# Half of the gathers of two neighbour sums moved from TensorE to GpSimd's indirect DMA

## The chip, the cores and the metric

The kernel runs on one core of one Trainium2 chip. The metric is the device time of one execution in microseconds, lower is better. The two runs of the kernel before took 7957.36 and 7962.47 us, median 7959.91.

## The reference, cut to what matters

A graph of 3125 nodes with 48 features and 103125 edges (50000 random ones in both directions and one loop a node), sorted by destination, goes through four pre-norm layers. The first is GraphSAGE with two neighbour means, and these two sums are what the change touches:

```python
def _sage_mean(x, src, dst, W_self, W_neigh, b, n_nodes):
    deg = jax.ops.segment_sum(jnp.ones((src.shape[0],), x.dtype), dst, num_segments=n_nodes)
    agg = jax.ops.segment_sum(x[src], dst, num_segments=n_nodes)
    h_neigh = agg / jnp.maximum(deg, 1.0)[:, None]
    return x @ W_self + h_neigh @ W_neigh + b

h = jax.nn.relu(_sage_mean(features, src, dst, W_self1, W_neigh1, b1, n))
out = _sage_mean(h, src, dst, W_self2, W_neigh2, b2, n)
```

Three more layers follow: a relational sum, a gated sum with layer norm, and a softmax-weighted sum. Their code is the same before and after.

## The kernel before, in words

The program is a chain of phases, with a barrier of all engines at the end of each. `setup_phase`, `count_phase`, `sort_phase` and `keys_phase` bring the edges into an order of chunks of 128 edges. The 128 edges of a chunk have their destinations in one tile of 128 nodes, and each half (64 edges) has its sources in one tile. There are 1134 chunks (`SLOTS`), padded ones included. For every edge slot SBUF holds its meta data in `s.edge` (`SLOTS` x 8 values a partition): the lane of source and destination, and the field `REL`, which is source node times 8 plus edge type. A table in DRAM has for each unit of 3 chunks a row of 12 words: words 0 to 7 say from which tiles the halves of the chunks gather, and words 8 to 11 at which place in PSUM the chunks of the unit two before are added.

Then `neighbour_sums` (line 854) runs as `sum1`, a `sage_phase` with small dense products, `neighbour_sums` again as `sum2`, and the second `sage_phase`. `relation_phase`, `relation_sums` (whose GpSimd fetches rows of a table by indirect DMA at line 1429), `max_phase` and two `weighted_sums` with their join phases come after.

In `neighbour_sums` the node features lie in `s.xp` as three bf16 parts of 49 columns each, 147 together (`WIDE`), for 25 tiles of 128 nodes; the 49th column is the one that counts. The loop has 63 turns (`TURNS`) of 18 chunks, which are 6 units of 3 chunks (`UN`), or two halves h of 9 chunks. Within a turn:

- SP (lines 870 to 875) brings the source lanes of 9 chunks as one row, broadcast to all partitions, into `keys[h]`, once `hot_t[h]` of before is built.
- VectorE (lines 940 to 951) builds one-hots: `hot_t[h]` (edge source lane against partition, two blocks q of 64 columns, line 945), which takes rows out of a node tile, and `hot_d[h]` (edge against destination lane, 9 operations at line 949), which adds rows into a node tile.
- TensorE's `gather` (line 879) loads the unit's table row of 12 words into registers by `load_row`, waits for `hot_t` (first unit of a half only) and for the free `rows` buffer, and does 6 matmuls (line 887): for 3 chunks and 2 blocks, one-hot times the tile of `xp` that a register names, into PSUM.
- ScalarE (line 930) casts the 441 columns from PSUM to `msg[b]` as bf16.
- TensorE's `add` (line 890) waits for `hot_d` (first unit of a half only) and for `msg`, and does 6 matmuls, lines 898 and 900, into `acc`, at places that registers name.

TensorE's order is written out by hand in `turn`: at each slot u it gathers unit u + 2, then adds unit u. `rows` and `msg` have three buffers. In the last turn the slots u = 4 and 5 gather nothing: they load a table row of 12 words and add. GpSimd has no program in this phase.

```python
for u in range(6):
    if final and u > 3:
        load_row(s, pe, i * 6 + (u + 2))
    else:
        gather(i, (u + 2) // 6, (u + 2) % 6)
    add(i, u)
```

Names used below: an "adding slot" is one in which TensorE adds without a gather; "head of a sum" is what lies between the phase's start and the first gather.

## Time and profile before

| what | us |
|---|---|
| two runs of the kernel | 7957.36 and 7962.47, median 7959.91 |
| the profiled execution, device time | 7940.28 |
| its span (first to last instruction) | 7938.5 |
| TensorE busy with matmuls | 4851.7 (61%) |
| TensorE busy loading weights | 3522.4 (44%) |
| VectorE busy | 3921.8 (49%) |
| ScalarE busy | 2074.7 (26%) |
| GpSimd busy | 2656.4 (33%) |

The span is measured on one profiled execution, whose own device time stands beside it; the median comes from other runs. Busy shares are means over the whole program, in which phases follow one another, so a share says little about one phase. The trace gives, for each instruction, its line, its start and length and what ended the idle time of its engine before it; "issue" there is idle time in which the engine waited for nothing that the profile shows. An engine name with a q (PEldq, SPq) marks what its sequencer does: register loads, register arithmetic, the issue of a DMA.

### The profile page before, as it was taken

What the parts mean: (1) busy time and instruction counts of PE and PEld (TensorE: products, weight loads), DVE (VectorE), ACT (ScalarE), POOL (GpSimd) and SP (SyncE); (2) the same over time, 40 slices, a digit from 0 to 9 for tenths busy, and PEclk for the clock granted to TensorE, in tenths of its full rate; (3) what the DMA queues carried; (4) which work ended last, traced back from release to release, by engine and by line L of the source; (5) the groups of instructions that cost most, each with busy time, mean ns of one, the idle gap of its engine ahead of it and who ended that gap; (6) DMA issues with size and microseconds to landing.
All of it is one profiled execution on the core that took longest, in us unless ns stands there. A gap on an engine that the chain in (4) does not pass through costs nothing. (4 is left out here: it accounts for less than half of the span.)

```text
span 7938.5 us, 148009 instructions
## 1 busy us (share of the span) xinstructions
PE 4851.7 (61%) x31049; PEld 3522.4 (44%) x31055; DVE 3921.8 (49%) x13804; ACT 2074.7 (26%) x6254; POOL 2656.4 (33%) x3473
## 2 busy tenths in 40 slices
PE   2777772666665666666666666544666666566665
PEld 1454541444444444444555555433444444344443
DVE  6444441222222222222677787756566666655555
ACT  0222220111111111111455555432222222222222
POOL 0677772000000000000677777643333333222222
PEclk9655565555555555555555555555555555555555
DMA  7111118111110111110566666795111111011110
GB/s 186 38 39 38 38 39 48 33 34 34 33 34 26 34 34 34 33 34 21 133 150 152 150 154 150 134 101 77 53 52 52 52 52 52 29 33 33 34 33 28
DMA packets 712894, 500.23 MB, mean 63 GB/s; under 512 B 438088, under 2 KB 623889, under 8 KB 712721
## 3 DMA queue, kind: packets, MB, share of 16 engines
q1 hardware_dynamic: 582354, 444.58, 21.0%
q0 software_dynamic: 62464, 51.45, 5.5%
q10 hardware_dynamic: 68036, 3.70, 1.0%
q8 instruction: 22, 0.36, 0.0%
q14 instruction: 18, 0.15, 0.0%
HBM read 407.93 MB, written 91.12 MB: 63 GB/s over the span
## 5 line engine op out<-in xcount | busy, mean ns | idle before, releaser
L1429 POOL DMA_INDIRECT rels_rows<-table_r,rels_stage x1134 | 1142.2, 1007 | 3038.6 <-ACT rels_stage L1476 2704.2
L887 PE MATMUL sum_rows<-xp,sum_hot_t 128*128 x4536 | 745.2, 303 | 829.8 <-issue 820.8
L949 DVE TENSOR_SCALAR sum_hot_d<-iota_b,edge 128x128 bf16<-128x128 bf16 x2268 | 397.5, 249 | 1498.1 <-PE sum_acc L900 1498.1
L887 PEld LDWEIGHTS sum_rows<-xp,sum_hot_t 128*128 128x128 bf16 x4536 | 471.7, 104 | 1042.4 <-issue 919.5
L1022 PE MATMUL sum_acc<-sum_msg,sum_hot_e 128*128 128x98 bf16 x3402 | 872.4, 260 | 13.9 <-issue 5.9
L747 POOL DMA_INDIRECT sorted<-sort_edge,sort_at x816 | 782.8, 959 | 279.9 <-issue 246.5
L930 ACT CAST sum_msg<-sum_rows 128x441 bf16<-128x441 f32 x756 | 400.9, 530 | 1818.7 <-PE sum_rows L887 1818.7
L1452 PE MATMUL rels_acc<-rels_scaled,rels_hot_d 128*128 128x48 f32 x2268 | 527.7, 416 | 488.4 <-ACT rels_scaled L1488 457.8
L1024 PE MATMUL sum_acc<-sum_msg,sum_hot_e 128*128 128x49 bf16 x3402 | 747.8, 220 | 0.0
L1452 PEld LDWEIGHTS rels_acc<-rels_scaled,rels_hot_d 128*128 128x128 f32 x2268 | 498.0, 329 | 518.2 <-issue 518.2
L1010 PE MATMUL sum_rows<-xp,sum_hot_t 128*128 x2268 | 373.5, 303 | 418.2 <-DVE sum_full L1146 258.5
L1497 ACT ACTIVATE rels_gate_out<-rels_gate,rels_shift,rels_coef 128x48 f32<-128x48 f32 x1134 | 381.3, 415 | 811.0 <-DVE rels_shift L1539 785.8
L898 PE MATMUL sum_acc<-sum_msg,sum_hot_d 128*128 128x98 bf16 x2268 | 583.4, 260 | 11.2 <-issue 3.2
L1058 ACT COPY sum_low<-sum_rows 128x147 f32<-128x147 f32 x756 | 212.4, 281 | 1279.8 <-PE sum_rows L1010 1195.5
L900 PE MATMUL sum_acc<-sum_msg,sum_hot_d 128*128 128x49 bf16 x2268 | 498.5, 220 | 0.0
L1088 POOL TENSOR_TENSOR sum_full<-sum_full,sum_near 128x144 f32<-128x144 f32 x378 | 187.6, 496 | 881.0 <-DVE sum_near L1144 875.3
L1010 PE MATMUL sum_rows<-dp,sum_hot_t 128*128 x1134 | 220.7, 303 | 418.8 <-issue 215.9
L1010 PEld LDWEIGHTS sum_rows<-xp,sum_hot_t 128*128 128x128 bf16 x2268 | 235.8, 104 | 525.7 <-issue 463.2
L1444 PE MATMUL rels_pq<-p,rels_hot_s_t 128*128 x2268 | 449.7, 261 | 0.0
L1090 POOL TENSOR_TENSOR sum_full<-sum_full,ex 128x147 f32<-128x147 f32 x378 | 169.3, 448 | 826.4 <-DVE sum_full L1146 826.3
L1022 PEld LDWEIGHTS sum_acc<-sum_msg,sum_hot_e 128*128 128x128 bf16 x3402 | 353.8, 104 | 183.7 <-issue 64.5
L1128 DVE TENSOR_TENSOR sum_hot_e<-iota,edge 64x1152 bf16<-64x1152 f32 x252 | 354.4, 1406 | 163.4 <-PE sum_acc L1024 160.6
(339 smaller groups left out, 8393.5 us busy)
## 6 DMA issues: line engine op xcount, KB each, us to landing
sum_keys<-lane_row SPq DMA_DIRECT2D x504, 288.0 KB
rels_weights<-weight_row SPq DMA_DIRECT2D x189, 384.0 KB
rels_keys_s<-lane_row SPq DMA_DIRECT2D x189, 192.0 KB
rels_keys_d<-lane_row SPq DMA_DIRECT2D x189, 192.0 KB
sorted<-sentinel SPq DMA_DIRECT2D x9, 3528.0 KB
gates<-rels_gate_out SPq DMA_DIRECT2D x189, 147.0 KB
sum_full<-gates SPq DMA_DIRECT2D x378, 73.5 KB
rels_gate<-sorted SPq DMA_DIRECT2D x189, 144.0 KB
```

The source lines that it names most:

```text
L747: pool.indirect_dma_start(d.sorted1, bass.IndirectOffsetOnAxis(ap=at[h][:, u:u + 1], axis=0), edge[h][:, u, :], None).then_inc(s_sent[h], 16)
L887: last = pe.matmul(rows[b][:, c * WIDE:(c + 1) * WIDE], hot_t[h][q][:, b * UN + c, :], s.xp[:, bass.ds(tile_at(s, pe, c * Q + q), 1), :], ...
L898: pe.matmul(acc[:, bass.ds(place, PITCH)], hot_d[h][:, b * UN + c, :], msg[b][:, c, 0:PITCH], start=False, stop=False, skip_group_check=True)
L900: last = pe.matmul(acc[:, bass.ds(place + F1, F1)], hot_d[h][:, b * UN + c, :], msg[b][:, c, PITCH:WIDE], start=False, stop=False, skip_gr ...
L930: act.copy(msg[b][:, :, :], rows[b][:, 0:UN * WIDE].rearrange("p (c w) -> p c w", w=WIDE)).then_inc(s_msg, 1)
L949: last = dve.tensor_scalar(hot_d[h][:, c, :], s.iota_b[:, :], s.edge[:, bass.ds(i * TURN + (h * HALF + c), 1), LANE_D], None, ALU.is_equal)
L1010: last = pe.matmul(rows[b][:, c * WIDE:(c + 1) * WIDE], hot_t[h][q][:, b * UN + c, :], nodes, start=q == 0, stop=q == PARTS - 1)
L1022: pe.matmul(acc[:, bass.ds(place, PITCH)], hot_e[h][q][:, b * UN + c, :], msg[u][:, c, 0:PITCH], start=False, stop=False, skip_group_check ...
L1024: last = pe.matmul(acc[:, bass.ds(place + F1, F1)], hot_e[h][q][:, b * UN + c, :], msg[u][:, c, PITCH:WIDE], start=False, stop=False, skip ...
L1429: pool.indirect_dma_start(rows[h][:, u, :], None, d.table_r, bass.IndirectOffsetOnAxis(ap=stage[h][:, u:u + 1], axis=0)).then_inc(s_rows[h ...
L1444: last = pe.matmul(place(GDIM + 1, PQ), hot_s_t[q][h][:, c, :], s.p3[:, bass.ds(tile_at(s, pe, c // UN * ROW + c % UN * Q + q), 1), :], st ...
L1452: last = pe.matmul(acc[:, bass.ds(tile_at(s, pe, c // UN * ROW + BLOCK_WORDS + c % UN), 1), 0:F], hot_d[h][:, c, :], scaled[h][:, c, :], s ...
```

## The change

In both neighbour sums the units u = 1, 3 and 5 of a turn are no longer gathered by TensorE. The node parts `xp` are written to DRAM as `xp_rows` (3200 rows of 147 bf16 values, 294 bytes) at the head of each sum, ahead of the table. VectorE makes the source node numbers of all slots (`source`, the field `REL` shifted right by 3). For each odd unit ScalarE copies three columns of it to `stage[j]`, and GpSimd issues three indirect DMAs, one a chunk, that bring 128 rows each into `brought[j]`; TensorE's add of this unit then reads `brought[j]` instead of `msg`. For an odd unit TensorE loads only the 4 words of the table row that name the places. The even units go as before, with `rows` and `msg` in the order j = u // 2 and a wait for `hot_t` ahead of each gather.

```diff
@@ -851,7 +851,16 @@
 PLACE_MAX = (BANKS - 1) * 512 + (PER_BANK - 1) * PITCH
 
 
+def load_places(s, pe, row):
+
+    pe.reg_load(s.unit_regs[BLOCK_WORDS:ROW], s.table[0:1, bass.ds(row * ROW + BLOCK_WORDS, CHUNK_WORDS)])
+
+
+HANDS = 3
+
+
 def neighbour_sums(nc, s, d, name):
+
 
     with Phase(nc) as ctx:
         sb = lambda n, shape, dt=F32: ctx.enter_context(nc.sbuf_tensor(f"{name}_{n}", shape, dt))
@@ -859,14 +868,21 @@
         keys = [sb(f"keys{h}", [P, HALF * P], BF16) for h in range(2)]
         hot_t = [[sb(f"hot_t{h}{q}", [P, HALF, P], BF16) for q in range(Q)] for h in range(2)]
         hot_d = [sb(f"hot_d{h}", [P, HALF, P], BF16) for h in range(2)]
-        msg = [sb(f"msg{b}", [P, UN, WIDE], BF16) for b in range(3)]
+        msg = [sb(f"msg{j}", [P, UN, WIDE], BF16) for j in range(HANDS)]
+        brought = [sb(f"brought{j}", [P, UN, WIDE], BF16) for j in range(HANDS)]
+        stage = [sb(f"stage{j}", [P, UN], I32) for j in range(HANDS)]
+        source = sb("source", [P, SLOTS], I32)
         acc = ctx.enter_context(nc.psum_tensor(f"{name}_acc", [P, BANKS * 512], F32))
-        rows = [ctx.enter_context(nc.psum_tensor(f"{name}_rows{b}", [P, 512], F32)) for b in range(3)]
+        rows = [ctx.enter_context(nc.psum_tensor(f"{name}_rows{j}", [P, 512], F32)) for j in range(HANDS)]
         s_keys = [sem(f"keys{h}") for h in range(2)]
-        s_hot_t, s_hot_d, s_rows, s_msg, s_added, s_sum, s_step, s_tab = (sem(n) for n in ("hot_t", "hot_d", "rows", "msg", "added", "sum", "step", "tab"))
+        s_staged = [sem(f"staged{j}") for j in range(HANDS)]
+        s_brought = [sem(f"brought{j}") for j in range(HANDS)]
+        s_hot_t, s_hot_d, s_rows, s_msg, s_added, s_sum, s_step, s_tab, s_nodes, s_source, s_go = (
+            sem(n) for n in ("hot_t", "hot_d", "rows", "msg", "added", "sum", "step", "tab", "nodes", "source", "go"))
         with nc.Block() as block:
             @block.sync
             def _(sp):
+                sp.dma_start(node_rows(d.xp_rows, 0, P, 0, TILES), s.xp[:, :, :]).then_inc(s_nodes, 16)
                 bring_table(sp, s, d.tab_sum, s_tab)
                 with sp.Fori(0, TURNS) as i:
                     for h in range(2):
@@ -874,46 +890,60 @@
                         first = i * (TURN * P) + h * (HALF * P)
                         sp.dma_start(keys[h][:, :], row_of(d.lane_rows[0][bass.ds(first, HALF * P)]).broadcast_to([P, HALF * P])).then_inc(s_keys[h], 16)
 
+            @block.gpsimd
+            def _(pool):
+                pool.wait_ge(s_nodes, 16)
+                pool.sem_inc(s_go, 1)
+                with pool.Fori(0, TURNS) as i:
+                    for j in range(HANDS):
+                        pool.wait_ge(s_staged[j], i + 1)
+                        pool.sem_inc(s_go, 1)
+                        for c in range(UN):
+                            pool.indirect_dma_start(brought[j][:, c, :], None, d.xp_rows,
+                                                    bass.IndirectOffsetOnAxis(ap=stage[j][:, c:c + 1], axis=0)).then_inc(s_brought[j], 16)
+
             @block.tensor
             def _(pe):
                 def gather(i, ahead, u):
-                    b, h = u % 3, u // 3
+                    j, b, h = u // 2, u % 3, u // 3
                     load_row(s, pe, i * 6 + (ahead * 6 + u))
-                    if b == 0:
-                        pe.wait_ge(s_hot_t, i * 2 + (ahead * 2 + h + 3))
-                    pe.wait_ge(s_msg, i * 6 + (ahead * 6 + u + 1))
+                    pe.wait_ge(s_hot_t, i * 2 + (ahead * 2 + h + 3))
+                    pe.wait_ge(s_msg, i * 3 + (ahead * 3 + j + 1))
                     for c in range(UN):
                         for q in range(Q):
-                            last = pe.matmul(rows[b][:, c * WIDE:(c + 1) * WIDE], hot_t[h][q][:, b * UN + c, :],
+                            last = pe.matmul(rows[j][:, c * WIDE:(c + 1) * WIDE], hot_t[h][q][:, b * UN + c, :],
                                              s.xp[:, bass.ds(tile_at(s, pe, c * Q + q), 1), :], start=q == 0, stop=q == Q - 1)
                     last.then_inc(s_rows, 1)
 
                 def add(i, u):
-                    b, h = u % 3, u // 3
+                    j, b, h = u // 2, u % 3, u // 3
                     if b == 0:
                         pe.wait_ge(s_hot_d, i * 2 + (h + 1))
-                    pe.wait_ge(s_msg, i * 6 + (u + 4))
+                    if u % 2:
+                        pe.wait_ge(s_brought[j], i * (16 * UN) + 16 * UN)
+                    else:
+                        pe.wait_ge(s_msg, i * 3 + (j + 4))
+                    given = brought[j] if u % 2 else msg[j]
                     for c in range(UN):
                         place = place_at(s, pe, BLOCK_WORDS + c)
-                        pe.matmul(acc[:, bass.ds(place, PITCH)], hot_d[h][:, b * UN + c, :], msg[b][:, c, 0:PITCH],
+                        pe.matmul(acc[:, bass.ds(place, PITCH)], hot_d[h][:, b * UN + c, :], given[:, c, 0:PITCH],
                                   start=False, stop=False, skip_group_check=True)
-                        last = pe.matmul(acc[:, bass.ds(place + F1, F1)], hot_d[h][:, b * UN + c, :], msg[b][:, c, PITCH:WIDE],
+                        last = pe.matmul(acc[:, bass.ds(place + F1, F1)], hot_d[h][:, b * UN + c, :], given[:, c, PITCH:WIDE],
                                          start=False, stop=False, skip_group_check=True)
                     last.then_inc(s_added, 1)
 
                 def turn(i, final):
                     for u in range(6):
-                        if final and u > 3:
-                            load_row(s, pe, i * 6 + (u + 2))
+                        if u % 2 or (final and u > 3):
+                            load_places(s, pe, i * 6 + (u + 2))
                         else:
                             gather(i, (u + 2) // 6, (u + 2) % 6)
                         add(i, u)
                 pe.sem_inc(s_added, 6)
-                pe.sem_inc(s_rows, 6)
+                pe.sem_inc(s_rows, 3)
                 open_sums(pe, s, acc)
                 pe.wait_ge(s_tab, 16)
                 gather(0, 0, 0)
-                gather(0, 0, 1)
                 with pe.Fori(0, TURNS - 1) as i:
                     turn(i, False)
                 turn(TURNS - 1, True)
@@ -921,18 +951,33 @@
 
             @block.scalar
             def _(act):
+                def stage_rows(i, ahead, j):
+                    act.wait_ge(s_added, i * 6 + (ahead * 6 + 2 * j + 2))
+                    act.copy(stage[j][:, :], source[:, bass.ds(i * TURN + (ahead * TURN + (2 * j + 1) * UN), UN)]).then_inc(s_staged[j], 1)
+
+                def turn(i, final):
+                    for j in range(HANDS):
+                        act.wait_ge(s_rows, i * 3 + (j + 4))
+                        act.wait_ge(s_added, i * 6 + (2 * j + 1))
+                        act.copy(msg[j][:, :, :], rows[j][:, 0:UN * WIDE].rearrange("p (c w) -> p c w", w=WIDE)).then_inc(s_msg, 1)
+                        if j == 0:
+                            stage_rows(i, 0, 2)
+                        elif not final:
+                            stage_rows(i, 1, j - 1)
                 act.sem_inc(s_msg, 3)
-                with act.Fori(0, TURNS) as i:
-                    for u in range(6):
-                        b = u % 3
-                        act.wait_ge(s_rows, i * 6 + (u + 7))
-                        act.wait_ge(s_added, i * 6 + (u + 4))
-                        act.copy(msg[b][:, :, :], rows[b][:, 0:UN * WIDE].rearrange("p (c w) -> p c w", w=WIDE)).then_inc(s_msg, 1)
+                act.wait_ge(s_source, 1)
+                stage_rows(0, 0, 0)
+                stage_rows(0, 0, 1)
+                with act.Fori(0, TURNS - 1) as i:
+                    turn(i, False)
+                turn(TURNS - 1, True)
 
             @block.vector
             def _(dve):
                 dve.sem_inc(s_hot_t, 2)
                 steps = Steps(dve, s_step)
+                steps.done(dve.tensor_copy(source[:, :], s.edge[:, :, REL]))
+                dve.tensor_scalar(source[:, :], source[:, :], 3, None, ALU.logical_shift_right).then_inc(s_source, 1)
                 for h in range(2):
                     for q in range(Q):
                         last = dve.memset(hot_t[h][q][:, :, :], 0.0)
@@ -940,7 +985,7 @@
                 with dve.Fori(0, TURNS) as i:
                     for h in range(2):
                         dve.wait_ge(s_keys[h], i * 16 + 16)
-                        dve.wait_ge(s_rows, i * 6 + (h * 3 + 3))
+                        dve.wait_ge(s_rows, i * 3 + (h + 2))
                         for q in range(Q):
                             last = dve.tensor_scalar(block_of(hot_t[h][q][:, :, :], q), block_of(chunked(keys[h]), q), s.lane[:, 0:1], None, ALU.is_equal)
                         last.then_inc(s_hot_t, 1)
@@ -1735,6 +1780,7 @@
         dram = lambda n, shape, dt=F32: nc.dram_tensor(n, shape, dt).ap()
         d.table_r = dram("table_r", (NODES * RELS, F))
         d.sorted1 = dram("sorted1", (ROWS + PADS, EDGE))
+        d.xp_rows = dram("xp_rows", (NODES, WIDE), BF16)
         d.gates = dram("gates", (P, SLOTS * F1))
         d.lane_rows = [dram(f"lane_row{n}", (ROWS,), BF16) for n in range(2)]
         d.weight_row = dram("weight_row", (ROWS,))
```

TensorE's program in the first sum's loop. At slot 1 the kernel before has this (a `TENSOR_LOAD` is the load of table words into registers, `ISA` and `REGISTER_ALU` are register work; `sum_rows` is the PSUM buffer of a gather):

```order
L900 MATMUL sum_acc<-sum_msg,sum_hot_d 128x49
L829 ISA
L829 TENSOR_LOAD table
L883 REGISTER_ALU
L834 ISA
L887 MATMUL sum_rows<-xp,sum_hot_t 128x147
L834 ISA
```

After the change the same place has:

```order
L931 MATMUL sum_acc<-sum_msg,sum_hot_d 128x49
L856 ISA
L856 TENSOR_LOAD table
L923 ISA
L839 ISA
L929 MATMUL sum_acc<-sum_brought,sum_hot_d 128x98
L931 ISA
```

The load is followed by the add of `brought` at once; the six gather matmuls with their register work are gone from here, and the value for the wait on `brought` is worked out at line 923.

ScalarE's loop in the first sum had six casts (`sum_msg` from the PSUM rows), here the first two of them:

```order
L925 ISA
L929 REGISTER_ALU
L930 CAST sum_msg<-sum_rows 128x441
L928 REGISTER_ALU
L929 REGISTER_ALU
L930 CAST sum_msg<-sum_rows 128x441
L928 REGISTER_ALU
```

Now each of three casts is followed by a copy of index columns to `stage`:

```order
L971 ISA
L961 ISA
L962 CAST sum_msg<-sum_rows 128x441
L955 REGISTER_ALU
L956 ISA
L956 COPY sum_stage<-sum_source 128x3
L960 REGISTER_ALU
L961 REGISTER_ALU
L962 CAST sum_msg<-sum_rows 128x441
```

Three of the six casts have gone, and three small copies stand between the others.

GpSimd's program after the sort phase, where it had nothing ahead of the relation sum, now has in each sum this loop:

```order
L893 UNCONDITIONAL_BRANCH
L897 UNCONDITIONAL_BRANCH
L897 ISA
L902 DMA sum_brought<-xp_rows,sum_stage 128x147 x9
L897 REGISTER_ALU
L897 COMPARE_AND_BRANCH
```

These are nine DMAs a turn.

## Rows read from the trace of the kernel before

**Rows 1.** The page's first line.
```profile
span 7938.5 us, 148009 instructions
```

**Rows 2.** Windows of sum1 and of the relation sums; columns named in the first line.
```profile
core 0: us, PE busy (x) PEld busy (x) DVE busy (x) ACT busy (x) POOL busy (x), PEclk, DMA share, GB/s
1384.00:2484.00 1100.00, 680.61 (x4524) 470.36 (x4524) 279.56 (x1373) 199.37 (x376) 0.00 (x0) 0.50 0.11 33
...
3825.00:5455.00 1630.00, 998.47 (x5596) 839.68 (x5596) 1203.53 (x3352) 772.49 (x2793) 1129.69 (x1122) 0.50 0.68 140
```

**Rows 3.** Groups in 1500:2300 of sum1; after the bar: busy us, mean ns, idle before.
```profile
L887 PE MATMUL sum_rows<-xp,sum_hot_t 128*128 x1649 | 271.1, 303 | 301.9 <-issue 301.9
...
L949 DVE TENSOR_SCALAR sum_hot_d<-iota_b,edge 128x128 bf16<-128x128 bf16 x819 | 141.9, 249 | 549.8 <-PE sum_acc L900 549.8
...
L945 DVE TENSOR_SCALAR sum_hot_t<-sum_keys,lane 128x576 bf16<-128x576 bf16 x182 | 61.1, 377 | 43.1 <-PE sum_rows L887 43.1
```

**Rows 4.** TensorE in order of time, sum1: start, us, operation, [idle before].
```profile
1384.21 0.99 PE L887 MATMUL sum_rows<-xp,sum_hot_t 128*128 x6 [1.07 <-ACT sum_msg L930]
...
1702.11 1.00 PE L887 MATMUL sum_rows<-xp,sum_hot_t 128*128 x6 [1.13 <-issue]
...
1704.86 0.97 PE L887 MATMUL sum_rows<-xp,sum_hot_t 128*128 x6 [0.97 <-issue]
...
1707.58 1.00 PE L887 MATMUL sum_rows<-xp,sum_hot_t 128*128 x6 [0.94 <-issue]
...
1710.62 1.00 PE L887 MATMUL sum_rows<-xp,sum_hot_t 128*128 x6 [1.14 <-issue]
...
1713.35 0.97 PE L887 MATMUL sum_rows<-xp,sum_hot_t 128*128 x6 [0.94 <-issue]
...
1716.61 0.96 PE L887 MATMUL sum_rows<-xp,sum_hot_t 128*128 x6 [1.47 <-issue]
...
1719.66 0.97 PE L887 MATMUL sum_rows<-xp,sum_hot_t 128*128 x6 [1.17 <-issue]
...
2468.12 0.98 PE L887 MATMUL sum_rows<-xp,sum_hot_t 128*128 x6 [1.06 <-issue]
```

**Rows 5.** TensorE in order of time, the two adding slots that end sum2.
```profile
3627.01 0.26 PE L898 MATMUL sum_acc<-sum_msg,sum_hot_d 128*128 128x98 bf16 x1 [0.81 <-issue]
...
3628.68 0.26 PE L898 MATMUL sum_acc<-sum_msg,sum_hot_d 128*128 128x98 bf16 x1 [0.81 <-issue]
```

**Rows 6.** Line 829, 12 words (sum1), then 24 (relation sums): ns min/median/max.
```profile
L829 PEldq TENSOR_LOAD <-table x343: 844/849/852, 1400.7 to 2397.4; - x172
...
L829 PEldq TENSOR_LOAD <-table x181: 1613/1621/1977, 3831.2 to 5390.5; - x181
```

**Rows 7.** Relation sums' DMAs: page group, ns min/median/max, then order of time.
```profile
L1429 POOL DMA_INDIRECT rels_rows<-table_r,rels_stage x1134 | 1142.2, 1007 | 3038.6 <-ACT rels_stage L1476 2704.2
...
L1429 POOL DMA_INDIRECT rels_rows<-table_r,rels_stage x1134: 938/944/1691, 3808.8 to 5449.7; - x189
...
4708.12 1.26 DVE L1522 TENSOR_SCALAR rels_hot_d<-iota,edge 128x128 f32<-128x128 f32 x6
4708.77 1.06 POOL L1429 DMA_INDIRECT rels_rows<-table_r,rels_stage  x1 [0.30 <-issue]
...
4710.13 1.39 POOL L1429 DMA_INDIRECT rels_rows<-table_r,rels_stage  x1 [0.30 <-issue]
```

**Rows 8.** Order of time: head of sum1, and the output write that ends the program.
```profile
1375.59 7.17 SPq L875 DMA_DIRECT2D sum_keys<-lane_row  x4
...
1379.56 0.67 DVE L945 TENSOR_SCALAR sum_hot_t<-sum_keys,lane 128x576 bf16<-128x576 bf16 x2 [1.91 <-DMA sum_keys<-lane_row]
...
7932.65 2.50 SPq L1650 DMA_DIRECT2D out_dram<-join_y  x1
```

**Rows 9.** Sort's indirect DMAs (page group, landing), and the page's software queue.
```profile
L747 POOL DMA_INDIRECT sorted<-sort_edge,sort_at x816 | 782.8, 959 | 279.9 <-issue 246.5
...
DMA to landing us min/median/max: 2.1/2.2/3.0
...
q0 software_dynamic: 62464, 51.45, 5.5%
```

## The prediction

> **What bounds the kernel now.** I read the page's head first, then the windows by stage, then the groups of one stretch, the order of time of one turn, and last what TensorE's sequencer records. The program is a chain of stages with a barrier after each, so a stage that is shortened gives back its whole gain, and the last chain on the page (the final join only) says nothing about the neighbour sums. The span is 7938.5 us [rows 1]. Each neighbour sum is about 1100 us; in it TensorE is busy 681 us, VectorE 280, ScalarE 199, GpSimd nothing, at a granted clock of 0.50, the 1.2 GHz level [rows 2]. No busy share is near the whole, so the stage is bound by a chain or by issue. The groups say which: the gather's matmuls (L887) have 301.9 us of idle time before them in 800 us, all of it "issue", while VectorE mainly waits for TensorE [rows 3]. TensorE waits for nobody; its own instruction stream sets the time.
>
> The order of time shows the pattern [rows 4]. A turn (18 chunks, 6 units) takes 17.48 us: (2468.12 - 1384.21) / 62. Each unit is a slot: idle gap, 6 gather matmuls, 6 add matmuls. From one gather's start to the next I read 2.75, 2.72, 3.04, 2.73, 3.26 and 3.05 us. The gaps are 1.13, 0.97, 0.94, 1.14, 0.94 and, after the loop's branch, 1.47. So 0.94 to 0.97 is the plain gap, a second wait adds 0.20, and the branch some 0.5. A slot without the gap of the next one is 1.78 us, or 1.89 where the add waits for hot_d as well.
>
> What fills the gap is the load of the unit's table row into registers: TENSOR_LOAD takes 849 ns for 12 words, and 1621 ns in the relation stage for 24 words [rows 6]. That is 64 ns a word and 0.08 us fixed; I take the line through these two points as the law.
>
> **The change, part by part.**
>
> TensorE, units 1, 3 and 5 of a turn: the gather goes, the add stays, and the load is of 4 words. A slot that only adds exists already, at the very end of the stage: 3628.68 - 3627.01 = 1.67 us, 0.81 of it gap, so 0.86 of work [rows 5]; its load was still of 12 words. With 4 words the load should be 0.849 - 8 x 0.064 = 0.33 us, 0.52 less. As the program's order now stands, the gaps become:
> - unit 1: the plain 0.94, one more register instruction (0.07), less 0.52: 0.49
> - unit 3: two waits, 1.14 - 0.52 = 0.62
> - unit 5: 0.94 - 0.52 = 0.42
> - unit 0: 1.47 + 0.20 for the hot_t wait, which now stands before every gather, + 0.03: 1.70
> - unit 2: 1.14 + 0.04 = 1.18; unit 4: 1.14.
>
> The gaps sum to 5.55 us, the three full slots to 1.88 + 1.78 + 1.79 = 5.45, the three adds alone to 3 x 0.86 = 2.58. The turn is 13.6 us instead of 17.48: 3.9 us less, x 63 turns x 2 sums = 489 us. The small register items are estimates from the 0.94 to 0.97 spread; all of them together are under 0.2 us a turn, 25 us. The bounds of this term come from the load, which no row shows at 4 words. If it costs as much as at 12 words, the turn is 15.1 and the gain 300. If on the contrary TensorE were free of all gap in the adding slots, the turn would be 12.05 (less 1.53), just above what GpSimd, below, allows, and the gain 684. I take the line, since two measured sizes lie on it at either side of a factor of two.
>
> The Trainium skill, page "DMA: Bandwidth & Descriptors", section "Latency and other measured facts", gives tensor_load a floor of about 600 ns. The line through the trace's two points has only 0.08 us fixed, so rows and rule part here. By the rule the small load saves 0.25 us and not 0.52, and the time is 100 us longer than mine, an estimate from that page.
>
> GpSimd is idle in both sums, and gets 9 indirect DMAs a turn, 1134 in all. The relation stage runs the same kind: 128 rows from DRAM by one column of indices. There one takes 944 ns in the middle, 1007 ns in the mean, at most 1691, with 0.30 between two [rows 7]. So a turn costs 9 x 1.307 + 0.15 for the loop = 11.9 us, beside a TensorE turn of 13.6. It is hidden with 1.7 us to spare (12%). That is the thinnest cover in the change; each 0.1 us on one DMA above 1.49 us would cost 0.9 us a turn, 113 us in all. The rows are 294 bytes instead of 192, but as many; the scatter of the sort stage, with 224 bytes, takes 959 ns a DMA and lands in 2.2 us, at most 3.0 [rows 9].
>
> The wait for brought rows: the index column of a unit is staged right after that unit's add in the turn before (the third one at the head of its own turn). GpSimd needs 3.9 us for the three DMAs, landing takes 2.2, some 7 us with ScalarE's small copy, and the rows are wanted 12 to 13 us after the staging. Behind a late wait would stand the add, the next gather and with it everything, but the landing would have to take about 8 us first. The software queue took 5.5% of 16 engines' time for all its 51.45 MB [rows 9]; the two sums add 42.7 MB, which at the same time per byte, over 1714 us, is some 21% of the engines beside the keys' 11% [rows 2]. Cost: nothing.
>
> ScalarE gets three copies of 3 columns a turn and loses three of its six casts; it was idle 80% of the stage. It takes its instructions in order, so a cast can now stand behind a copy that waits for an add. The tightest case is the cast of unit 4's rows behind the staging for unit 1; it is free after unit 1's add, when unit 4's gather has not even begun. Cost: nothing.
>
> VectorE does what it did: 141.9 + 61.1 us in 800, 4.4 us a turn [rows 3], 33% of the shorter turn. hot_d of the first half may be rebuilt after unit 2's add and is needed 5.7 us later, for 1.6 us of work. Its two new operations on 1134 columns at the stage's start run while the keys are still on their way. Cost: nothing.
>
> The head of each sum: SP now writes xp to DRAM (3200 pieces of 294 bytes, 0.94 MB) ahead of the table and the keys. Today keys issued at 1375.59 are used at 1379.56 [rows 8], and the first gather follows behind hot_t. The nearest row is the output write of as many pieces of 192 bytes: issued at 7932.65, with the span ending at 7938.5, so under 6 us [rows 8]. I take 7 us more per sum, 14 in all, between 0 (all beside each other) and 20 (engines taken for the whole write, half as long again, and the first brought rows late) each. GpSimd's first three DMAs begin only after this write, but TensorE reaches unit 1's add two gathers later.
>
> **The sum.** The profiled execution is 7940.3 us with a span of 7938.5. 7940.3 - 489 + 14 = 7465. The runs shown have a median of 7959.9, 19.6 above the profiled execution; I carry that over: **7485 us**. About 2%, 159 us, is what a measurement of this kernel can tell from no change: below 7801 is faster, above 8119 slower.
>
> **The rivals.**
>
> A, mine: TensorE bound, small load on the line. 7485, its own range 7400 to 7600.
>
> B, the load does not shrink with its words. For it: no row has fewer than 12 words. Against it: 24 words take nearly twice as long as 12. The adding slots then stay at 1.67 us, the turn is 15.1, and the time 7485 + 1.5 x 126 = 7675. The Trainium skill's floor, told above, would land between A and B, at 7585.
>
> C, GpSimd becomes the bound because VectorE's tensor_scalars hold it up. For it: in the relation stage a DMA beside such operations takes 1.06 and 1.39 us instead of 0.94 [rows 7]. If GpSimd stood still in all of VectorE's 4.4 us, its turn would be 9 x 1.24 + 4.4 + 0.15 = 15.7 us, and the time 7485 + 2.1 x 126 = 7750. Against it: the mean over 1134 is only 1007, 0.06 above the middle, though VectorE was busy 74% of that stage [rows 2], much of it in tensor_scalars. The Trainium skill, "SBUF — State Buffer", section "Who interferes with whom", has this as a full block: while VectorE runs a two-port mode, GpSimd cannot write descriptors. By that rule alone the time is C's; the trace shows the stretch, but a small one.
>
> D, the other side: indirect DMAs of bf16 rows, 147 elements of 2 bytes at odd offsets, are dear in GpSimd. At the largest time seen, 1.69 us, a turn is 9 x 1.99 + 0.15 = 18.1 us, above 17.48, and the time is 7960 + 0.6 x 126 + 14 = 8050. It decides from a mean of 1.61 us on ((17.37 - 0.15) / 9 - 0.30). Against it: 944 ns with 192 bytes and 959 with 224 [rows 7, 9] are hardly different, so bytes do not set it.
>
> **How the numbers follow.** A 0.70, B 0.12, C 0.11, D 0.07. The time is A's. The range reaches down to 7380, where gaps overlap more than I count (turn 12.8), and up to 7690, which takes in B and leaves C and D out. Faster by over 2%: A, B and most of C, 0.90; within 2%: the rest of C and half of D, 0.07; slower: 0.03.
>
> **What would show it.** Right: unit slots of TensorE alternate between about 1.3 to 1.5 us and 2.9 to 3.5 us; TENSOR_LOAD appears with about 0.33 us; idle before the brought adds is "issue"; GpSimd is busy about 1.0 us x 9 in a turn and waits for ScalarE's staging in between; ScalarE waits for TensorE; the later stages keep their lengths. Wrong: TensorE's adds wait for GpSimd's DMA in every turn (C or D, told apart by the mean of one and whether it is longer beside VectorE); a 4-word load near 0.6 or 0.85 us (B); a head of more than 30 us in a sum.

## The result, and the profile after

The changed kernel takes 7537.76 us (two runs, 7535.75 and 7539.78) against 7959.91 before: ratio 0.947, 95% interval 0.9429 to 0.951, 422 us less. I had predicted 7485 in a range of 7380 to 7690. The profiled executions, 7940.28 and 7535.75, differ by 404.5 us; I had given 475 for that difference.

The head of the page after, with its line on the software queue:

```profile
span 7533.7 us, 143337 instructions
...
q0 software_dynamic: 98752, 94.20, 12.7%
```

Over the whole, the software queue takes 12.7% of the 16 engines where it took 5.5% [rows 9]: more than its bytes grew, which is the first sign of what follows.

TensorE in order of time over one turn of sum1 after the change, answering [rows 4]; L914 is the gather, L929 with `sum_brought` the first matmul of an adding slot:

```profile
1700.63 1.00 PE L914 MATMUL sum_rows<-xp,sum_hot_t 128*128 x6 [1.14 <-issue]
...
1703.07 0.26 PE L929 MATMUL sum_acc<-sum_brought,sum_hot_d 128*128 128x98 bf16 x1 [0.66 <-issue]
...
1705.10 0.97 PE L914 MATMUL sum_rows<-xp,sum_hot_t 128*128 x6 [1.18 <-DVE sum_hot_t L990]
...
1707.31 0.26 PE L929 MATMUL sum_acc<-sum_brought,sum_hot_d 128*128 128x98 bf16 x1 [0.44 <-issue]
...
1709.77 0.97 PE L914 MATMUL sum_rows<-xp,sum_hot_t 128*128 x6 [1.58 <-issue]
...
1712.19 0.26 PE L929 MATMUL sum_acc<-sum_brought,sum_hot_d 128*128 128x98 bf16 x1 [0.53 <-issue]
...
1714.18 1.00 PE L914 MATMUL sum_rows<-xp,sum_hot_t 128*128 x6 [1.14 <-issue]
```

From 1700.63 to 1714.18 is a turn of 13.55 us, where 13.58 was worked out. The reader should compare gap by gap. Units 0 to 5 have 1.58, 0.53, 1.14, 0.66, 1.18 and 0.44 us; the working had 1.70, 0.49, 1.18, 0.62, 1.14 and 0.42. The row that names VectorE as releaser has the same gap as its neighbours, so nothing was lost there.

The two rows that decide this, of line 856 (the load of 4 words) and line 902 (GpSimd's DMAs), min/median/max in ns:

```profile
L856 PEldq TENSOR_LOAD <-table x380: 330/333/367, 1398.3 to 3204.6; - x190
```

```profile
L902 POOL DMA_INDIRECT sum_brought<-xp_rows,sum_stage x1134: 942/947/1074, 1393.8 to 3196.6; - x189
```

The load of 4 words takes 333 ns; the line through [rows 6] gave 0.33 us. GpSimd's DMA keeps to 947 ns and never comes near the 1.69 of [rows 7].

So the steady turn is as forecast, and the 70 us must be missing elsewhere. Windows of sum1 after show where to look (columns as in [rows 2]):

```profile
1400.00:2130.00 730.00, 431.92 (x2905) 301.99 (x2905) 245.33 (x1186) 116.86 (x323) 461.42 (x488) 0.50 0.34 68
2140.00:2264.00 124.00, 61.58 (x415) 42.96 (x414) 33.59 (x163) 16.44 (x46) 64.39 (x68) 0.50 0.91 52
```

In the last 124 us of the sum the DMA engines are busy 91% of the time while moving less (52 GB/s against 68), and TensorE does 3.35 matmuls per us instead of 3.98. The software queue, which carries the indirect DMAs, has these rows for 1500:1750 and 2150:2264 (packets, MB, share of 16 engines):

```profile
q0 software_dynamic: 5324, 6.28, 16.4%
```

```profile
q0 software_dynamic: 2013, 2.37, 80.6%
```

At a rate that is lower (21 against 25 KB per us), the indirect DMAs take five times the share of the engines. TensorE's waits for these rows, in 2140:2264 (us in total, times, longest us):

```profile
PE sum_acc L929 <- DMA sum_brought<-xp_rows,sum_stage: 33.0, 23, 2.7
```

By the starts of the gathers, the turns of sum1 are 13.5 to 13.6 up to the 54th, and then 14.23, 16.75, 15.74, 17.28, 15.83, 16.68, 16.60 and 15.22. Sum2 has much the same. These are the padded slots: the 1134 chunks are an upper bound for the graph, and a slot without an edge has `REL` = 0, so all 128 rows of its DMA are row 0.

The head of sum1, answering [rows 8]:

```profile
1379.25 0.40 SPq L885 DMA_DIRECT2D xp_rows<-xp  x1
1379.69 2.99 SPq L825 DMA_DIRECT2D table<-table_sum  x1
1383.05 11.51 SPq L891 DMA_DIRECT2D sum_keys<-lane_row  x3
...
1393.39 0.67 DVE L990 TENSOR_SCALAR sum_hot_t<-sum_keys,lane 128x576 bf16<-128x576 bf16 x2 [9.60 <-DMA sum_keys<-lane_row]
...
1394.22 0.97 PE L914 MATMUL sum_rows<-xp,sum_hot_t 128*128 x6 [12.18 <-DVE sum_hot_t L990]
```

From the first DMA to the first gather it takes 15.0 us (before: 5.4), in sum2 14.6 (5.2).

The balance of the two profiled executions, stage by stage, from the starts of the stages' first DMAs (some rounding):

| term | forecast | measured |
|---|---|---|
| steady turn 17.48 to 13.54, x 126 | -489 | -496 |
| heads, with the first turn of each sum (+1.7) | +14 | +22 |
| padded turns and the slots behind them | 0 | +48 |
| both sums | -475 | -425 |
| stages ahead of the sums | 0 | +4 |
| relation and max stages, 1710.6 to 1726.9 | 0 | +16 |
| all | -475 | -404.5 |

I count the last two as no work of the change: in the experiments below that leave the relation stages' padding alone, these stages, with the same code, took from 1706 to 1716 us, and the first sum began between 1374.8 and 1378.2 us (before: 1375.0).

### The profile page after: what moved, and what is told of

It reads as the page before. It is cut to its first block and busy times, and to the rows that moved or that the text cites. A ratio compares the mean times of both kernels' runs of the same rounds, so it can differ in the third digit from the quotient of the medians.

```text
span 7533.7 us, 143337 instructions
## 1 busy us (share of the span) xinstructions
PE 4502.0 (60%) x28781; PEld 3290.8 (44%) x28787; DVE 3950.5 (52%) x13808; ACT 1947.3 (26%) x6254; POOL 3746.8 (50%) x4607
## 3 DMA queue, kind: packets, MB, share of 16 engines
q0 software_dynamic: 98752, 94.20, 12.7%
## 5 line engine op out<-in xcount | busy, mean ns | idle before, releaser
L902 POOL DMA_INDIRECT sum_brought<-xp_rows,sum_stage x1134 | 1073.7, 947 | 849.4 <-ACT sum_stage L956 428.2
L1067 PE MATMUL sum_acc<-sum_msg,sum_hot_e 128*128 128x98 bf16 x3402 | 872.3, 260 | 13.8 <-issue 5.9
L914 PE MATMUL sum_rows<-xp,sum_hot_t 128*128 x2268 | 374.1, 303 | 508.5 <-issue 351.6
L1055 PE MATMUL sum_rows<-xp,sum_hot_t 128*128 x2268 | 374.3, 303 | 417.8 <-DVE sum_full L1191 258.9
L914 PEld LDWEIGHTS sum_rows<-xp,sum_hot_t 128*128 128x128 bf16 x2268 | 235.8, 104 | 617.0 <-issue 554.0
L1055 PEld LDWEIGHTS sum_rows<-xp,sum_hot_t 128*128 128x128 bf16 x2268 | 235.9, 104 | 525.9 <-issue 463.1
L929 PE MATMUL sum_acc<-sum_brought,sum_hot_d 128*128 128x98 bf16 x1134 | 290.3, 260 | 256.1 <-issue 175.2
L1140 POOL TENSOR_TENSOR sum_low<-sum_full,sum_msg 128x147 f32<-128x147 f32 x756 | 423.7, 560 | 0.0
```

Of the source, the lines that this page charges most:

```text
L902: pool.indirect_dma_start(brought[j][:, c, :], None, d.xp_rows, bass.IndirectOffsetOnAxis(ap=stage[j][:, c:c + 1], axis=0)).then_inc(s_bro ...
L914: last = pe.matmul(rows[j][:, c * WIDE:(c + 1) * WIDE], hot_t[h][q][:, b * UN + c, :], s.xp[:, bass.ds(tile_at(s, pe, c * Q + q), 1), :], ...
L1055: last = pe.matmul(rows[b][:, c * WIDE:(c + 1) * WIDE], hot_t[h][q][:, b * UN + c, :], nodes, start=q == 0, stop=q == PARTS - 1)
L1067: pe.matmul(acc[:, bass.ds(place, PITCH)], hot_e[h][q][:, b * UN + c, :], msg[u][:, c, 0:PITCH], start=False, stop=False, skip_group_check ...
L1140: pool.tensor_tensor(low[u][:, :, :], full[u][:, :, :], msg[u][:, :, 0:F1], ALU.subtract).then_inc(s_rest, 1)
```

## The experiments

The changed kernel with one edit each, unless something else is said. e1_spread and e8_before_spread have four runs and e10_combined five; the others have one, so their totals carry no interval. Times stand beside runs of the kernel before on the same chips. It takes 7940.3 to 7940.5 us there, 19.5 us less than the 7959.9 above, and the totals expected for e1_spread, e2_same_row, e3_load12, e4_no_dma and e7_four_dma were counted from 7537.8; so they stand too high by about as much. For this reason an experiment is compared with 7537.8 only where the difference is large, and otherwise by the length of its stages and turns in the trace. Heads are counted from the table's load here, 14.5 and 14.2 us in the changed kernel's trace.

**e1_spread.** Padded slots name 128 different rows.

```diff
-                steps.done(dve.tensor_copy(source[:, :], s.edge[:, :, REL]))
+                steps.done(dve.tensor_scalar(pad[:, :], s.edge[:, :, LANE_D], 0.0, -float(RELS), ALU.min, ALU.mult))
+                steps.done(dve.tensor_scalar(pad[:, :], pad[:, :], s.lane[:, 0:1], None, ALU.mult))
+                steps.done(dve.tensor_tensor(pad[:, :], pad[:, :], s.edge[:, :, REL], ALU.add))
+                steps.done(dve.tensor_copy(source[:, :], pad[:, :]))
```

> The changed kernel's padded slots (the last 8 or 9 turns of each sum) all name source row 0; here a padded slot names the row of its own partition, so that 128 different rows are fetched. Nothing else changes but three operations of VectorE at the head. Theory (fetching one row 128 times is what is slow): the last turns fall from about 16 us to 13.54, 20 us a sum, 40 in all; time about 7498; the software queue's share of the engines in those turns falls from 80% to about 16%. Rival (the padded turns are slow for another reason, as the keys or the ring of the queue): turns stay at 16 us, time 7538.

Measured: 7466.5 us, ratio to before 0.9399 (0.9384 to 0.9415). The turns at the end of both sums are 13.5 to 13.6; from the table's load to the next stage sum1 takes 870.3 us instead of 896.4, sum2 870.8 instead of 897.6, 53 us together. Some 4 of these lie in the heads, the rest at the padded end. The relation stages were 13 us shorter and the start 4.5 earlier than in the execution above. The edit touches neither, and this is most of what the whole came out below 7498. The software queue in 2120:2230:

```profile
q0 software_dynamic: 2336, 2.75, 10.9%
```

Back to a small share, with more bytes. The theory holds. The share fell in the ordinary turns too, from 16.4% to 12.6% in 1500:1750, with 6.22 MB instead of 6.28: ordinary chunks also hold padded slots, and these had named row 0 as well. There it cost TensorE nothing, as the turns are 13.5 to 13.6 us in both.

**e2_same_row.** Every slot names row 0.

```diff
-                dve.tensor_scalar(source[:, :], source[:, :], 3, None, ALU.logical_shift_right).then_inc(s_source, 1)
+                dve.tensor_scalar(source[:, :], source[:, :], 31, None, ALU.logical_shift_right).then_inc(s_source, 1)
```

> Every slot names source row 0 (the odd units' rows are left out of the sums, the work is as before). Theory (one row fetched 128 times is slow): all 63 turns take about 16 us, so 54 turns x 2.6 us x 2 = 280 us more, time about 7815 to 7850. Rival: the data's addresses do not matter, 7538, and only the last turns are long.

Measured: 7747.5 us. The turn is 16.09 us at the median in sum1 and 16.06 in sum2, from the first to the last, and the software queue in 1500:1750 stands at this:

```profile
q0 software_dynamic: 4554, 5.37, 79.2%
```

Naming one row makes every turn as long as the padded ones. The sums grew by 232 us and not by 280, as the turn is 15.8 us in the mean, and the relation stages were 18 us shorter than in the execution above; so the total is 68 us under the lower end of the expectation, with the mechanism as expected.

**e9_eight_rows.** As e1_spread, but the partition's number divided by 16 takes the place of the number: 8 rows, each 16 times in a DMA.

```diff
+                steps.done(dve.tensor_scalar(band_i[:, :], band_i[:, :], 4, None, ALU.logical_shift_right))
...
-                steps.done(dve.tensor_scalar(pad[:, :], pad[:, :], s.lane[:, 0:1], None, ALU.mult))
+                steps.done(dve.tensor_scalar(pad[:, :], pad[:, :], band[:, 0:1], None, ALU.mult))
```

> Padded slots name 8 different rows, each 16 times in a DMA, instead of 128 rows (first experiment) or one. Theory (the price is paid for each repeat of one row, and falls with the repeats): the last turns are back at 13.54 us, time about 7470. Rival (what counts is that all reads fall into one small region, here 2.4 KB): the last turns stay near 16 us, time about 7530.

Measured: 7465.9 us, last turns 13.52 to 13.62. A landing that is only somewhat slow would be hidden in the turns, so the queue must decide. In 2130:2240 it has:

```profile
q0 software_dynamic: 2336, 2.75, 13.3%
```

That is 13.3% where 128 different rows take 10.9% with the same packets and bytes, and one row takes 80.6% with fewer. So reading within a small region is not what is slow. Reading one row 16 times costs a little, about a fifth more engine time, and reading one row 128 times costs about nine times as much. Nothing between 16 and 128 repeats was run.

**e3_load12.** The adding slots load the whole row of the table.

```diff
-                            load_places(s, pe, i * 6 + (u + 2))
+                            load_row(s, pe, i * 6 + (u + 2))
```

> The adding slots load 12 words instead of 4. Theory (the sequencer's load stands in the path at 64 ns a word): 0.516 us x 3 a turn in the turns that do not wait for DMAs, 54 x 2 of them, 167 us, and up to 195 with the rest; turn 15.1 us, time 7705 to 7733. Rival (the sequencer runs ahead and the load is partly hidden, or GpSimd sets the turn anyway): less than 60 us more.

Measured: 7665.3 us, a turn of 15.07 us: 1.53 more, for 3 x 0.516 = 1.55. The gaps of its adding slots:

```profile
1703.71 0.26 PE L929 MATMUL sum_acc<-sum_brought,sum_hot_d 128*128 128x98 bf16 x1 [1.17 <-issue]
...
1708.45 0.26 PE L929 MATMUL sum_acc<-sum_brought,sum_hot_d 128*128 128x98 bf16 x1 [0.94 <-issue]
...
1713.84 0.26 PE L929 MATMUL sum_acc<-sum_brought,sum_hot_d 128*128 128x98 bf16 x1 [1.04 <-issue]
```

Each is 0.50 or 0.51 above its counterpart in the changed kernel. Nothing of the load is hidden. The whole grew by 127.5 only, or 71 a sum, less than expected. The relation stages were 11 us shorter, and the padded turns did not grow: they stay near 15.1 (one of 15.85), and TensorE's waits for these DMAs fall from 55 to 22 over both sums. These padded turns are even about 1 us shorter than the changed kernel's, although the load is longer and the queue takes the same share (80.4% in 2220:2330). So the rate at which the queue serves one row does not by itself set 16 us. Why TensorE waits so much more when its own stream is shorter is not shown.

**e4_no_dma.** No indirect DMAs in the sums.

```diff
-                        for c in range(UN):
-                            pool.indirect_dma_start(brought[j][:, c, :], None, d.xp_rows,
-                                                    bass.IndirectOffsetOnAxis(ap=stage[j][:, c:c + 1], axis=0)).then_inc(s_brought[j], 16)
...
-                    if u % 2:
-                        pe.wait_ge(s_brought[j], i * (16 * UN) + 16 * UN)
-                    else:
+                    if u % 2 == 0:
```

> GpSimd issues no DMA in the sums, the brought buffers are zeroed once and TensorE's adds of odd units wait for nothing (the odd units' rows are left out of the sums). Theory (TensorE's own stream sets the first 54 turns): a turn is 13.54 us less at most three waits' cost, 13.0 to 13.54, in all 63 turns; with the padded turns' 40 us gone the time is 7430 to 7495. Rival (the supply of rows by GpSimd or the DMA queue paces the sum in every turn): the turn falls to 12.5 us or less, time under 7400.

Measured: 7427.1 us, all turns 13.3, the padded ones too. With GpSimd's DMAs and the three waits gone the turn falls by 0.23 us of 13.54, no more than three waits would cost at the price found in e6_one_wait. TensorE's own stream sets the turn; GpSimd and the queue do not, outside the padding.

**e7_four_dma.** A fourth DMA for each odd unit.

```diff
+                        pool.indirect_dma_start(again[j][:, :], None, d.xp_rows,
+                                                bass.IndirectOffsetOnAxis(ap=stage[j][:, 0:1], axis=0)).then_inc(s_brought[j], 16)
...
-                        pe.wait_ge(s_brought[j], i * (16 * UN) + 16 * UN)
+                        pe.wait_ge(s_brought[j], i * (16 * UN + 16) + 16 * (UN + 1))
```

> A fourth indirect DMA for each odd unit, into a buffer that nobody reads. Theory (GpSimd's turn is 9 x 1.25 + 0.2 = 11.4 us under TensorE's 13.54; with 12 it is 15.2 and the bound): turn 15.2 us, with TensorE waiting for the DMA in every turn; the padded turns, which land slowly, go to about 21; time 7780 to 7800. Rival (rows are landed by then, GpSimd's time is no bound up to here): turn 13.54, time 7540 to 7560.

Measured: 7777.9 us, turns of 15.07 and 15.15 at the median, padded ones near 21. The waits in 1400:2130 of sum1 (us, times, longest):

```profile
PE sum_acc L932 <- DMA sum_again<-xp_rows,sum_stage: 148.0, 139, 2.4
...
POOL sum_brought L903 <- ACT sum_stage L959: 1.8, 6, 0.3
```

GpSimd no longer waits for work, and TensorE waits for its rows in most of the units. A turn of 15.07 over 12 DMAs is 1.256 us each, 0.95 for the DMA and 0.30 between two. With the change's nine that is 11.3 us: the cover of the change is 2.2 us a turn, a little more than the 1.7 I gave it.

**e5_act_write.** ScalarE issues the write of `xp`.

```diff
-                sp.dma_start(node_rows(d.xp_rows, 0, P, 0, TILES), s.xp[:, :, :]).then_inc(s_nodes, 16)
...
+                act.dma_start(node_rows(d.xp_rows, 0, P, 0, TILES), s.xp[:, :, :]).then_inc(s_nodes, 16)
```

> ScalarE issues the write of xp to DRAM, so that SP's queue has only the table and the keys. Theory (table and keys stand behind the write in one queue, which is why a head takes 12.3 to 14.5 us and not 5.3): the head falls to 6 to 8 us, 10 to 15 us off the whole. Rival (the write takes all 16 engines, whichever queue it is in): head 12 us or more, nothing gained.

Measured: 7506.5 us, but the gain is not in the heads. They are 11.8 and 11.5 us against 12.2 to 13.3 in the other experiments, and the first turn grows from 15.1 to 17.3. With the write in a queue of its own (q10) beside the keys (q1), the queues have in 1377:1387:

```profile
q10 hardware_dynamic: 3137, 0.92, 83.5%
```

The theory falls. The rival holds, though its bound of 12 us was set 0.2 to 0.5 too high: the write takes the engines, whichever queue it stands in. The Trainium skill says the same on the page "DMA: Bandwidth & Descriptors", section "Issuing engines are not separate DMA queues": DMAs from all issuing engines run on the same 16 DMA engines and interleave; the two heads agree. The rest of the difference lies in the relation stages and the start of the program. I leave open why the padded turns of this run, and of e6_one_wait, were 0.1 to 0.9 us shorter than in the changed kernel's trace.

**e6_one_wait.** The wait for `hot_t` that repeats an earlier one is left out.

```diff
-                    pe.wait_ge(s_hot_t, i * 2 + (ahead * 2 + h + 3))
+                    if u != 2:
+                        pe.wait_ge(s_hot_t, i * 2 + (ahead * 2 + h + 3))
```

> The second gather of the first half no longer waits for hot_t, which the first gather of that half has waited for already. Theory (a wait that is met at once costs TensorE's stream 0.2 us): turn 13.34 instead of 13.54, 22 to 25 us off the whole. Rival (a met wait is free): no difference.

Measured: 7487.8 us. Of the 50 us, 19 are again the relation stages' (1708.0) and 26 the sums', where the heads and padded turns were shorter too. What the edit does is read from the steady turn: it is 13.45 instead of 13.54 in sum1 and 13.47 instead of 13.58 in sum2, and the gap of the slot is 1.44 to 1.48 instead of 1.54 to 1.58. A met wait, one whose condition is fulfilled already, costs TensorE's stream 0.1 to 0.14 us, not the 0.2 that I had read from the gaps of [rows 4]. Over 126 turns that is 11 to 14 us.

**e8_before_spread.** The kernel before, with padded slots of the relation sums' gather spread over 128 rows.

```diff
+                if name == "sum1":
+                    steps.done(dve.tensor_scalar(pad[:, :], s.edge[:, :, LANE_D], 0.0, -float(RELS), ALU.min, ALU.mult))
+                    steps.done(dve.tensor_scalar(pad[:, :], pad[:, :], s.lane[:, 0:1], None, ALU.mult))
+                    steps.done(dve.tensor_tensor(s.edge[:, :, REL], pad[:, :], s.edge[:, :, REL], ALU.add))
```

> The kernel before (not the changed one), with the padded slots of the relation sums' gather spread over 128 rows. In the trace of before the last 450 us of that stage do 151 weighted matmuls per 150 us instead of 222, at an engine share of 0.91. Theory (it is the same row fetched 128 times there too): the stage falls from 1711 us to about 1580, time about 7810. Rival (padding slows that stage for another reason): 7940.

Measured: 7820.4 us against 7940.4, ratio 0.9849 (0.9833 to 0.9866), 120 us less; the relation and max stages are 123 us shorter (1587.8 for 1710.6). The effect had stood in the trace of the kernel before all the time. Its software queue in 3830:5000 and in 5200:5440, both within the relation sums:

```profile
q0 software_dynamic: 27808, 21.41, 11.1%
```

```profile
q0 software_dynamic: 3795, 2.92, 58.2%
```

and this experiment's in 5200:5370:

```profile
q0 software_dynamic: 3296, 2.54, 6.6%
```

**e10_combined.** The spread of e8_before_spread in the changed kernel, for the sums and the relation sums at once, and the left-out wait.

> The changed kernel, with the padded slots spread over 128 rows once, for the two sums and the relation sums, and without the second wait for hot_t. Theory: the gains add, as they lie in different stretches: 7466.5 of the first experiment, less 120 in the relation sums, less 11 for the wait (0.09 us a turn): 7335, ratio to before 0.924. Rival (the relation sums' gain goes to another wait of the changed kernel, or the two overlap): 7400 or more.

Measured: 7331.1 us (7326.8 to 7335.0), ratio to before 0.9233 (0.9221 to 0.9246). The sums take 863.2 and 865.0 us, the relation and max stages 1586.6. The gains add, and this version beats both kernels: 609 us under the one before on the same chip. e6_one_wait, on the same chip and with the padding as it was, has sums of 883.4 and 884.9 us; so the padded slots cost the two sums 40 us there.

## Why the prediction was right, and where it was wrong

**The bound.** TensorE's stream was read as the bound from gaps marked "issue". In all but the padded turns it was: without any DMA the turn is 13.3 us, with them 13.54.

**The turn.** 13.6 us from gaps of [rows 4], the adding slot of [rows 5] and the load's line through [rows 6]; measured 13.54. The step that carried most risk was the price of a 4-word load, and the line held within a few ns. That the gaps came out right as a sum is in part luck: the price of 0.20 for the repeated wait made unit 0 too long by 0.12 us, and the other five gaps, too short by 0.10 together, made up for it. With the whole row loaded, the turn is rival B's 15.1 to within 0.03. The Trainium skill's page "DMA: Bandwidth & Descriptors", section "Latency and other measured facts", gives a floor of about 600 ns; 333 ns is below it, so for this load the measurement decides.

**GpSimd's cover.** Forecast 11.9 us a turn, measured 11.3, since a DMA took 947 ns in the mean here and not 1007. Rival C fell: VectorE was busy 34% of the window 1400:2130, nearly all of it in tensor_scalar work on bf16, and no DMA was longer than 1.07 us. The Trainium skill's full block ("SBUF — State Buffer", "Who interferes with whom") would have given 15.7 us a turn, an estimate; it does not show on GpSimd's side. VectorE's side did pay: its hot_t operation went from 377 to 420 ns in the mean (longest 581 instead of 389), its hot_d from 249 to 261, and without the DMAs in e4_no_dma they are back at 375 and 248. As VectorE is idle two thirds of the time, this cost nothing. Rival D fell with the same 947: rows of 294 bytes at odd offsets do not make GpSimd's DMA dearer.

**The wait for brought rows.** This step failed. I wrote that it costs nothing, with 2.2 us of landing from the sort's scatter [rows 9] against about 8 that would be needed, and a fifth of the engines' time from the mean share of the queue. The landing came from a scatter in which each edge has a place of its own. The mean share did hold the effect, but spread over the whole program: the 240 us that e8_before_spread's section shows at 58.2% are nearly a third of all the time that the 5.5% stand for. In padded slots all indices are equal; the queue then takes 80% of 16 engines, and the turn is 16 us. This cost 48 us of the 475 in the trace above, and 40 by the pair told under e10_combined. e1_spread and e2_same_row show the cause from either side, taken away and everywhere, and e9_eight_rows narrows it: 16 repeats of a row in a DMA are harmless, 128 are not.

**The head.** The term was there and mis-sized: 7 us a sum, measured 9.5 to the first gather, counted from the sum's first DMA, and 1.7 more in the first turn. In the other traces in which SP issues the write, the head is 12.7 to 13.8 us instead of 15.0 and 14.6, so 7.4 to 8.5 more than before: about 2 us of the miss belong to this one execution. I took the output write as the nearest row, and it is cheaper: its 3129 packets take 75.5% of the engines' time in 7933:7937, which is 3 us of all 16, while the write of `xp` takes 8.4 us of all 16 for 3137 larger ones (the row in e5_act_write). The keys pass through the same engines, and another queue does not help.

**Outside the sums.** 20 us of the missing 70 are a difference between two executions in stages that the change does not touch. Against the medians the miss is 53 us, nearly all of it padding and heads.

## What to carry to other kernels

Price the instruction stream of a sequencer as carefully as its matmuls: a table load of 64 ns a word and waits of 0.1 us were a third of each slot here. The load's price could be read off the trace before the change; that of a wait came out twice too high from the gaps, and took a run to find. For an indirect DMA, ask what the indices are, the padded ones too: 128 equal indices cost about nine times the engine time of 128 different ones here, and eight different rows cured most of it. Look at the queue's share in windows along a stage, not over the whole, since a mean of 5.5% hid 58% at the end of one.

## What the runs showed of the hardware that I had not expected

- 128 reads of one DRAM row in an indirect DMA: 80.6% of 16 engines at 2.37 MB in 114 us. Per DMA of 128 rows of 294 bytes (37.6 KB) that is 23.3 us of engine time, summed over the 16. The ordinary turns take 3.9 (16.4% at 6.28 MB in 250 us), some padded slots included; 128 different rows take 2.6 (e1_spread, 10.9% at 2.75 MB in 110 us), and eight rows, each read 16 times, 3.2 (e9_eight_rows, 13.3%). In the relation sums, with rows of 192 bytes, it is 18.8 us (58.2% at 2.92 MB in 240 us) against 1.7 once the rows are spread (6.6% at 2.54 MB in 170 us). Where in the path the equal addresses meet was not measured.
- TENSOR_LOAD of TensorE's sequencer is linear in its words: 333, 849 and 1621 ns for 4, 12 and 24.
- GpSimd's indirect DMA costs about 0.95 us and 0.30 between two, at 192, 224 and 294 bytes a row alike: 944 ns in the middle, 959 in the mean and 947 in the middle. Beside it, VectorE's bf16 tensor_scalar of 576 columns took 420 ns in the mean instead of 375.
